# Last attend in split products, register loads ahead of the experts, and a new order of the engines' programs

## What was changed

1. attend of the last batch uses the split operands pts and vs like the other batches, and waits for their LO parts; the plain fp32 buffers v_last and p_last are gone. ScalarE's v_hi(7) moves from ahead of h_low(2) to behind pt_hi(7), and VectorE gets pt_lo(7) and v_lo(7).
2. On TensorE the register loads e0 to e7 = chosen(...) stand ahead of, and apart from, the expert products.
3. At the head, x_hi(1) and c_hi(1) come before wv_high on ScalarE, the addition of the two biases and rstd1(0) come before wv_low on GpSimd, and first_v(1) comes before scores(0) on TensorE. The tile warm is a quarter as wide, is cleared first, and is read four times over by a broadcast view.
4. The rest of all four programs has a new order; the stages are the same. New helpers (mc_first, mc_high, t_first, wv_high, mc_second, x1_low, mc_low, wv_low, bias_sum) only wrap the lines that stood in their place.

```diff
--- before.py
+++ after.py
@@ -80,7 +80,7 @@
         mask = sb("mask", [P, 2 * P])
         half_neg = sb("half_neg", [P, QT])
         ones_col = sb("ones_col", [P, 2])
-        warm = sb("warm", [P, 4 * P], bf16)
+        warm = sb("warm", [P, P], bf16)
 
         wq_sum = sb("wq_sum", [P, KD])
         wqc = sb("wqc", [P, KD, D])
@@ -105,9 +105,7 @@
         ts = sb("ts", [P, 2, KD, P], f32r)
         vs = sb("vs", [P, 2, 2, QT, D], f32r)
         prob = sb("prob", [P, SC])
-        v_last = wkT_sb
         z_last = wqT_sb
-        p_last = mc_f[:, :, :].rearrange("p k n -> p (k n)")[:, 0:SC]
         d_last = wqc[:, 0, :].rearrange("p (k a r) -> p k a r", k=KD, a=2)
         pts = sb("pts", [P, 2, SC], f32r)
...
             for done in ("pow_ok", "mask_ok", "id_ok"):
                 pool.wait_ge(q[done], 1)
-            pool.wait_ge(q["mc_f0"], 1)
-            pool.wait_ge(q["mc_f1"], 1)
-            pool.wait_ge(q["mc_hi"], 1)
-            sub_lo(mc[LO][:, :, :], mc_f[:, :, :], mc[HI][:, :, :], q["mc_lo"])
+
+            mc_low()
+            bias_sum()
             rstd1(0)
-            pool.wait_ge(q["wv_hi"], 1)
-            sub_lo(wvs[LO][:, :, :], wv_sb[:, :, :], wvs[HI][:, :, :], q["wv_lo"])
-            pool.wait_ge(conv_b_in, 16)
-            pool.wait_ge(base_b_in, 16)
-            g.tensor_tensor(bias8[:, :], conv8[:, :], base8[:, :], ALU.add).then_inc(q["bias8_ok"], 1)
-
+            wv_low()
             x_lo(2)
             rstd1(1)
+            rstd1(2)
...
                 act.wait_ge(q["v_ready"], b + 1)
                 if b >= 2:
                     act.wait_ge(q["o_ready"], b - 1)
-                copy_hi(v_last[:, :, :] if b == B - 1 else vs[:, b % 2, HI, :, :], v_ps[b], q["v_hi"])
+                copy_hi(vs[:, b % 2, HI, :, :], v_ps[b], q["v_hi"])
 
             def exps(b):
 
@@ -406,7 +413,7 @@
                 act.wait_ge(q["pt_ready"], b + 1)
                 if b >= 1:
                     act.wait_ge(q["o_ready"], b)
-                copy_hi(p_last[:, :] if b == B - 1 else pts[:, HI, :], ps_s[:, 0:SC], q["pt_hi"])
+                copy_hi(pts[:, HI, :], ps_s[:, 0:SC], q["pt_hi"])
...
             for k in range(KD):
                 act.dma_start(wkT_sb[:, k, :], wkT[k * P:(k + 1) * P, :]).then_inc(wk_in[k], 16)
-            act.wait_ge(q["mc_ready"], 1)
-            copy_hi(mc_f[:, 0, :], mc_ps[0], q["mc_f0"])
-            act.wait_ge(q["mc_f0"], 1)
-            act.wait_ge(q["mc_f1"], 1)
-            copy_hi(mc[HI][:, :, :], mc_f[:, :, :], q["mc_hi"])
-            act.wait_ge(q["t_ready"], 1)
-            copy_hi(t_f[:, :, :], t_ps, q["t_f_ok"])
-            act.wait_ge(wv_in, 16)
-            copy_hi(wvs[HI][:, :, :], wv_sb[:, :, :], q["wv_hi"])
+
+            mc_first()
+            mc_high()
+            t_first()
             x_hi(1)
             c_hi(1)
+            wv_high()
+            v_hi(0)
             exps(0)
-            v_hi(0)
             t_hi(1)
             pt_hi(0)
-            u_hi(0)
             x_hi(2)
+            c_hi(2)
             v_hi(1)
-            c_hi(2)
             split_base_weights()
...
+            relu(0)
             z_squares(3)
-            v_hi(6)
+            relu(1)
+            exps(6)
             t_hi(7)
-            relu(0)
-            exps(6)
-            relu(1)
+            e2 = chosen(2)
             pt_hi(6)
-            e2 = chosen(2)
             select_down(2, e2)
+            e3 = chosen(3)
             z_hi(4)
-            e3 = chosen(3)
-            v_hi(7)
+            select_down(3, e3)
             h_low(2, e2)
-            select_down(3, e3)
             z_squares(4)
+            relu(2)
+            z_hi(5)
             exps(7)
-            z_hi(5)
-            relu(2)
             h_low(3, e3)
             z_squares(5)
             pt_hi(7)
-            relu(3)
+            v_hi(7)
             e4 = chosen(4)
             select_down(4, e4)
+            relu(3)
             e5 = chosen(5)
+            h_low(4, e4)
             select_down(5, e5)
-            h_low(4, e4)
             z_hi(6)
+            relu(4)
             h_low(5, e5)
             z_squares(6)
-            relu(4)
             z_squares(7)
             z_hi(7)
             e6 = chosen(6)
...
+            v.memset(warm[:, :], 0.0).then_inc(q["warm_ok"], 1)
             v.memset(ones_col[:, :], 1.0).then_inc(q["ones_ok"], 1)
-            v.memset(warm[:, :], 0.0).then_inc(q["warm_ok"], 1)
             v.memset(raw(hb[R:R + 4, :, :]), 1.0).then_inc(q["hone_ok"], 1)
...
+            mc_second()
             moments1(0)
-            dve.wait_ge(q["x_hi"], 1)
-            sub_lo(xs[:, 1, LO, :, :], xT_sb[:, 1, :, :], xs[:, 1, HI, :, :], q["x1_lo"])
+            x1_low()
             row_max(0)
+            moments1(1)
             c_lo(1)
+            discriminator()
+            t_lo(1)
+            pt_lo(0)
             v_lo(0)
-            discriminator()
-            pt_lo(0)
-            t_lo(1)
-            moments1(1)
             moments1(2)
             row_max(1)
             residual(0)
+            moments2(0)
+            v_lo(1)
...
+            h_lo(0)
             pt_lo(6)
             t_lo(7)
-            h_lo(0)
+            v_lo(6)
             z_lo(4)
+            h_sum(2)
             h_lo(1)
             row_max(7)
+            residual(6)
             finish(0)
-            h_sum(2)
-            residual(6)
-            finish(1)
             z_lo(5)
             h_lo(2)
+            inverse_sums(7)
+            moments2(6)
             h_sum(3)
-            moments2(6)
-            inverse_sums(7)
+            pt_lo(7)
+            v_lo(7)
             argmin(2)
-            finish(2)
+            finish(1)
             last_tile(0)
             last_tile(1)
             h_sum(4)
+            h_lo(3)
+            finish(2)
             z_lo(6)
-            h_lo(3)
             normalize_last()
             h_sum(5)
             finish(3)
+            argmin(3)
...
 
             def attend(b):
 
-                if b == B - 1:
-                    pe.wait_ge(q["pt_hi"], b + 1)
-                    pe.wait_ge(q["v_hi"], b + 1)
-                else:
-                    pe.wait_ge(q["pt_lo"], b + 1)
-                    pe.wait_ge(q["v_lo"], b + 1)
+                pe.wait_ge(q["pt_lo"], b + 1)
+                pe.wait_ge(q["v_lo"], b + 1)
                 if b >= 1:
                     pe.wait_ge(q["x2_ok"], QT * b)
                 for m, j, k, first, stop in ((0, 0, 0, True, True), (1, 1, 0, True, False), (1, 2, 1, False, True)):
-                    if b == B - 1:
-                        last = mm(o_ps[b][m], p_last[:, j * P:(j + 1) * P], v_last[:, k, :], first, stop)
-                        if stop:
-                            last.then_inc(q["o_ready"], 1)
-                    else:
-                        last = mm_split(o_ps[b][m], [pts[:, h, j * P:(j + 1) * P] for h in (HI, LO)],
-                                        [vs[:, b % 2, h, k, :] for h in (HI, LO)], first, stop)
-                if b < B - 1:
-                    last.then_inc(q["o_ready"], 1)
+                    last = mm_split(o_ps[b][m], [pts[:, h, j * P:(j + 1) * P] for h in (HI, LO)],
+                                    [vs[:, b % 2, h, k, :] for h in (HI, LO)], first, stop)
+                    if m == QT - 1 and stop or b == B - 1 and stop:
+                        last.then_inc(q["o_ready"], 1)
 
             def transpose_z(b):
                 pe.wait_ge(q["z_ok"], QT * (b + 1))
                 if b == 0:
                     pe.wait_ge(q["lossc_ok"], 1)
                 elif b == B - 1:
-                    pe.wait_ge(q["pt_hi"], B)
+                    pe.wait_ge(q["pt_lo"], B)
                     pe.wait_ge(q["t_lo"], B - 1)
                 else:
                     pe.wait_ge(q["z_sq"], KD * b)
@@ -1127,8 +1149,9 @@
 
 
             pe.wait_ge(q["warm_ok"], 1)
+            zeros = warm[:, :].rearrange("p (a n) -> p a n", a=1).broadcast_to((P, 4, P))
             for _ in range(WARM):
-                mm(ps_y[1][:, :], warm[:, 0:P], warm[:, :], True, True)
+                mm(ps_y[1][:, :], warm[:, :], zeros, True, True)
 
             for k in range(KD):
                 pe.wait_ge(wk_in[k], 16)
@@ -1139,8 +1162,8 @@
                         last.then_inc(q["mc_ready"], 1)
             first_t()
             first_v(0)
+            first_v(1)
             scores(0)
-            first_v(1)
             project_t(1)
             fold(0)
             transpose_p(0)
@@ -1149,80 +1172,88 @@
             scores(1)
             attend(0)
             project_t(2)
+            transpose_p(1)
             fold(1)
-            transpose_p(1)
             project_v(2)
             scores(2)
             attend(1)
             project_t(3)
+            project_v(3)
+            transpose_z(0)
             transpose_p(2)
-            transpose_z(0)
-            project_v(3)
+            fold(2)
             scores(3)
             attend(2)
```

(266 more changed lines are left out.)

4 lines of the change are left out of this document (2 added, 2 removed).

## The program it belongs to

```python
# attention: key = value = ctx, causal
q = einsum('bsd,dh->bsh', layernorm(x), w_q)
k = einsum('bsd,dh->bsh', ctx, w_k); v = einsum('bsd,dh->bsh', ctx, w_v)
attn = softmax(where(causal, einsum('bqh,bkh->bqk', q, k) / 16, -inf))
x = x + einsum('bqk,bkh->bqh', attn, v)
# feed forward on z = layernorm(x): a base product and one chosen expert per batch
base = einsum('btd,od->bto', z, base_W) + base_b
losses = (einsum('bd,ed->eb', (z*z).mean(1), inv_var)
          - 2 * einsum('bd,ed->eb', z.mean(1), mu * inv_var) + const) / D
idx = argmin(losses, axis=0)                     # expert of each batch
h = relu(einsum('btd,bdr->btr', z, down_W[idx]) + down_b[idx])       # r = 64
a = einsum('btr,brd->btd', h, up_W[idx]) + up_b[idx]
y = einsum('btd,bod->bto', a, conv_W[idx]) + conv_b[idx]
x = x + base + y
```

## Where the time went without the edit

| what | value |
|---|---|
| median of 3 runs | 91.35 us (91.17 to 91.75) |
| profiled execution, its own time | 92.13 us |
| profiled execution, its span | 90.3 us |
| TensorE matmul busy | 84.7 us (94%) |
| VectorE, ScalarE, GpSimd busy | 69.8 us (77%), 61.5 us (68%), 46.1 us (51%) |
| chain that ended last | TensorE 87%, VectorE 3%, ScalarE 3%, issue 2% |
| memset of warm, 128x256 words | 0.87 to 1.14 us |
| first TensorE instruction starts, last one ends | 1.20 us, about 87.3 us |

### Profiler output for the unedited kernel

How to read it: one execution, slowest core, us unless ns; L and a number is a source line. 1 busy time by engine, 2 the same in 40 slices (tenths; PEclk the granted TensorE clock), 3 DMA queues, 4 the chain that set the end, 5 groups by cost and what they waited for, 6 DMA issues and landing times.

```text
span 90.3 us, 2167 instructions
## 1 busy us (share of the span) xinstructions
PE 84.7 (94%) x634; PEld 75.5 (84%) x634; DVE 69.8 (77%) x224; ACT 61.5 (68%) x184; POOL 46.1 (51%) x79
## 2 busy tenths in 40 slices
PE   4999989999999999999999999999999898899960
PEld 1286867898899997999699999999999797799950
DVE  4415195898989999779897989999999598928580
ACT  2204819673786999695799799768989655997520
POOL 5001990089298868989949949858400543000000
PEclk9999999999999999999999999999999999999999
DMA  0999999999999940000000000550024020030336
GB/s 13 337 300 341 364 354 349 362 367 369 343 348 349 348 143 0 0 0 4 0 0 7 0 7 4 116 120 0 4 73 165 1 90 26 0 116 7 134 119 212
DMA packets 12874, 13.30 MB, mean 147 GB/s; under 512 B 1104, under 2 KB 12416, under 8 KB 12800
## 3 DMA queue, kind: packets, MB, share of 16 engines
q1 hardware_dynamic: 12576, 12.92, 44.8%
q10 hardware_dynamic: 288, 0.26, 0.8%
HBM read 10.53 MB, written 2.10 MB: 140 GB/s over the span
## 4 chain that ended last, share of the span: by engine, by line
PE 87%; DVE 3%; ACT 3%; issue 2%; DVEq 0%; ACTq 0%
PE ps_y L908 24%; PE ps_t L908 15%; PE ps_v L908 13%; PE ps_o L908 11%; PE ps_s L908 9%; PE ps_h L908 7%; PE ps_z L1024 3%; PE ps_s L988 3%; DVE xs L617 2%; PE ps_z L908 1%; ACT zs L468 1%; ACT t_f L370 1%; ACT xs L370 1%; ACT wvs L370 1%; DVE ha L711 0%
## 5 line engine op out<-in xcount | busy, mean ns | idle before, releaser
L908 PE MATMUL ps_t<-xs,mc 128*128 128x256 f32 x84 | 11.3, 284 | 0.3 <-DVE xs L617 0.3
L621 DVE BATCH_NORM_STATS2 stats<-x_sb 128x6 f32<-128x256 f32 x30 | 11.1, 409 | 0.5 <-DMA x_sb<-in_x 0.5
L908 PEld LDWEIGHTS ps_t<-xs,mc 128*128 128x128 f32 x84 | 10.5, 189 | 0.8 <-DVE xs L617 0.7
L253 POOL TENSOR_TENSOR xs<-xT_sb,xs 128x512 fp32r<-128x512 f32 x6 | 7.7, 1288 | 6.6 <-ACT xs L370 6.6
L908 PE MATMUL ps_v<-wvs,cs 128*128 128x256 f32 x72 | 10.1, 288 | 0.0
L908 PE MATMUL ps_y<-wbs,zs 128*128 128x256 f32 x72 | 9.5, 283 | 0.1
L908 PEld LDWEIGHTS ps_v<-wvs,cs 128*128 128x128 f32 x72 | 9.0, 189 | 0.0
L908 PEld LDWEIGHTS ps_y<-wbs,zs 128*128 128x128 f32 x72 | 8.7, 188 | 0.2
L908 PE MATMUL ps_o<-vs,pts 128*128 128x256 f32 x63 | 8.7, 282 | 0.0
L400 ACT ACTIVATE prob<-prob,nmax,rs 128x128 f32<-128x128 f32 x8 | 3.9, 492 | 6.8 <-DVE nmax L658 6.8
L292 POOL TENSOR_SCALAR z<-x_sb,negm,rs 128x256 f32<-128x256 f32 x14 | 7.7, 560 | 0.9 <-issue 0.5
(11 more groups left out here) (158 smaller groups left out, 220.9 us busy)
## 6 DMA issues: line engine op xcount, KB each, us to landing
xT_sb<-in_xT SPq DMA_DIRECT2D x8, 256.0 KB, 7.1
cT_sb<-in_ctxT SPq DMA_DIRECT2D x8, 256.0 KB, 7.1
x_sb<-in_x SPq DMA_DIRECT2D x8, 256.0 KB, 7.2
cw_sb<-in_conv_wT SPq DMA_DIRECT2D x4, 512.0 KB, 7.6
out<-x_sb SPq DMA_DIRECT2D x7, 256.0 KB, 2.1
up_sb<-in_up_aug SPq DMA_DIRECT2D x2, 260.0 KB, 6.1
dw_sb<-in_down_w SPq DMA_DIRECT2D x1, 512.0 KB, 8.6
ua<-ua SPq DMA_DIRECT2D x1, 512.0 KB, 4.5
```

What stands on the lines that cost most here:

```text
L253: g.tensor_tensor(lo, src, raw(hi), ALU.subtract).then_inc(done, 1)
L621: v.bn_stats(stats[:, b % 2, t, :], src[:, b, t, :]).then_inc(st_ok, 1)
L908: return t.matmul(dst, lhsT, rhs, start=start, stop=stop, skip_group_check=True)
```

## Expected

TensorE was taken to bound the kernel, with a matmul running 84.7 of 90.3 us. The terms 0.22 + 0.3 + 0.1 + 0.7 - 0.6 - 0.1 gave 0.6 us off 91.35, so 90.7 us, range 89.7 to 92.0.

## Timing with the edit

New time over old: 0.986, so faster.

The changed kernel took 90.15 us (median of 5 runs, 89.79 to 91.06) against 91.35 us, a ratio of 0.986 with a 95% interval of 0.981 to 0.990. The profiled execution took 91.06 us, its span 89.3 us against 90.3.

A forecast was written before the change was run, and what follows sets the result against it.

The forecast's parts named there:

- The start: Head: TensorE's 0.3 us wait for the LO part of x of batch 1 goes; the narrower memset gives 0.1 us.
- The tail's terms: Tail: 0.7 us back from waits at experts, 0.22 us less work, minus new waits of 0.6 and 0.1 us.
- TensorE bounds the kernel, so only its waits, its work and its start can pay: Whole kernel: TensorE runs matmuls 84.7 of 90.3 us, so gains come only from its waits, less work, earlier start.
- The waits of 0.7 and 0.3 us in front of experts shrink, 0.7 us back: Tail: the new order and earlier register loads shrink TensorE's waits in front of experts; 0.7 of 1.0 us counted.
- The earlier register loads: Tail: with the new order they shrink the waits in front of experts, 0.7 of 1.0 us together; no separate size.
- Attend of the last batch: 0.22 us less work, a new wait of about 0.6: Tail: split matmuls take 1.07 us against 1.29, but attend waits about 0.6 us on a longer path through ScalarE and VectorE.
- the wait at losses(4): Tail: a small new wait of 0.1 us, as only base(5) stands between transpose_z(7) and losses(4).

## Looking back

### Why the prediction was right on the time, and where its steps missed

The forecast was 90.7 us, 0.6 us off. The kernel took 90.15 us, 1.2 us off 91.35 (ratio 0.986, 0.981 to 0.990), which is inside the stated range of 89.7 to 92.0 us and twice the forecast gain. By the traces the parts did not come where they were forecast. The start was to give 0.4 us and gave 0.07 in the profiled pair. The tail's terms (0.7 from waits and 0.22 from less work, less 0.6 and 0.1 for new waits) made 0.2, and the tail gave 0.72. Nothing was forecast for the middle, and it gave 0.24. That the time fell inside the range is in part luck.

**The main cause.** TensorE is busy for 94% of the span, and the changed kernel saves 0.72 us in the last 25 us in front of the final expert (25.02 to 24.30 us) and 0.24 us in the middle. In the tail two things work together. First, the new order has attention of the last batch ahead of base(3) and base(4) behind expert(3), and VectorE makes the LO part of h of batch 3 before z_lo(6), the LO part of z of batch 6. Then neither expert(3) nor transpose_z(7) waits: down(5) to expert(3) fell from 1.37 to 0.53 us. With that one VectorE operation put back late the changed kernel's ratio rose from 0.987 to 1.000, the wait being 1.43 us. Second, the register loads stand ahead of larger products. With the loads put back in front of their experts the ratio rose to 1.003, and 1.78 us of idle time stood in front of four experts. Each is worth the whole gain inside the new order. Moved alone in the kernel before, the VectorE operation gained nothing (ratio 1.006), and neither did the loads (1.005), though two of these stood in bad places, behind short transposes. No run moved the last attend or base(4) alone, so their part is read from the traces.

**"TensorE bounds the kernel, so only its waits, its work and its start can pay": right.** The tail's length, whichever head was in front of it, was 25.02 us in both traces with the old tail and 24.28 to 24.32 us in four with the new one. What an engine in front delivers too late is added to that: 1.08 us in the kernel before with only its tail changed (ratio 1.007).

**"The waits of 0.7 and 0.3 us in front of experts shrink, 0.7 us back": too small, and wrong as a mechanism.** Both waits went, and the two places gave 1.22 us start to start. But I counted the 0.7 us as a wait that costs what it lasts. It did not. When only that wait was removed from the kernel before, by making the LO part of h of batch 3 ahead of z_lo(6), expert(3) started 0.43 us earlier and transpose_z(7), which stands directly behind it, 0.11 us, and the time did not fall. In the kernel before z of the last batch was ready at 77.57 us, and transpose_z(7) had begun at 77.62. VectorE had worked without idle time from 72.28 us until then, so the order of its two operations only decided which operand came last. In the changed kernel z is ready at 76.61 us and base(4) stands in between. Whether an earlier z alone would have done it, with z_lo(6) behind the normalisation, was not run.

**The earlier register loads, counted as the 0.3 us wait among the two above: the term most mis-sized.** I read 0.3 us from the kernel before, as that is the only wait of this kind that its profile names. A load itself takes about 0.3 us on TensorE's sequencer (median 0.306 us in the kernel before, in the changed one and in the changed one with its loads put back), and 0.15 us of register operations follow. What it costs TensorE depends on what TensorE still has to do when its sequencer comes to it: behind base products, scores or attend there was none (expert(0) at 64.67 us followed scores(7) at once), behind the losses' eight small products it was 0.3 to 0.7 us of idle TensorE, behind the four transposes of transpose_z(5) 0.57 us, behind the four matmuls of down(5) 0.17 us. The new order puts short pieces in front of experts 0, 1, 3 and 4, so with the loads left in front of their experts it exposed 1.78 us. The move of the loads bought back what the order would have cost. The Trainium skill says in "Perfetto Trace Analysis", section "Sequencer Loop", that a sequencer pushes engine instructions into a queue and executes control instructions itself. The gaps agree with it: they stand where little was queued. No run here shows the queue itself.

**"Attend of the last batch: 0.22 us less work, a new wait of about 0.6": right as a mechanism, both sizes a little smaller.** Attend with the piece behind it took 1.62 us start to start against 1.78, in the kernel before and in the changed one with the plain products put back, so 0.16 less, and TensorE idled 0.39 us in front of it (0.55 start to start), until VectorE had subtracted v's parts at 70.33 us. With the plain products put back in the changed kernel that wait went, the tail took 0.34 us less and the ratio was 0.981 (0.977 to 0.986). So by the traces this part of the change costs about 0.35 us. The times agree but do not prove it, as the intervals of 0.981 and of the changed kernel's 0.987 (0.982 to 0.992) overlap. The Trainium skill, "FP8 and Floating Point Precision", section "TensorE Precision Notes", has true fp32 as four passes through the array; here the plain product took 0.43 us (0.86 for two) and one split matmul 0.12 us (1.07 for nine), 3.6 times as much, so three matmuls in place of one save little, and both operands' LO parts have to be made first.

**"The start gives 0.4 us": not shown.** With the old start put back the ratio was 0.987 as with the new one, each to within half a per cent. TensorE's first instruction began 0.23 us earlier (0.97 against 1.20 us), but TensorE then waited 0.52 us for wqc, the query weights that VectorE scales and centres. The wait of 0.33 us for x's LO part did go. From the first projection to scores(1) five traces with the old start took 10.68 to 10.71 us and five with the new one 9.96 to 10.34. The sixth is the changed kernel's first trace: there TensorE waited 0.45 us for the value weights and 0.41 us for the conv weights, this piece took 11.29 us, and scores(1) began only 0.07 us earlier than in the kernel before. The part ahead of the first projection varies between executions by more than the change moves (the last section has the numbers): scores(1) began at 17.22 to 18.30 us with the old start and at 16.79 to 18.30 us with the new one. What the new start gives in the mean stays open.

**Not foreseen:** the wait in front of transpose_z(5) for z_squares(4) (+0.39 us start to start), and 0.24 us from the middle, which I did not look at and did not isolate. For the wait at losses(4), forecast as 0.1 us, base(5) with what stood behind it took 0.19 us longer start to start.

### What to carry to other kernels

On an engine that works through one program in order, a wait may be the shadow of another: before pricing it, look when the next piece's own operand is ready, and whether the engine that makes both has any idle time. Put a register load where a long piece of work is queued in front of it, not behind a short piece, and look again whenever the order changes. Parts of a reordering don't add up: undo each in the finished kernel as well as trying it alone in the old one, and be ready to find one part, here the split last attend, that the others are paying for.

### What the runs showed of the hardware that I had not expected

The first fp32 products, on the way to the combined weights, run at two speeds. There are four pairs of matmuls; the second and third of them, before and then after:

```profile
5.35 1.06 PE L908 MATMUL ps_o<-wkT_sb,wqc 128*128 128x256 f32 x2
6.21 0.65 PE L908 MATMUL ps_t<-wkT_sb,wqc 128*128 128x256 f32 x2
```

```profile
5.16 0.59 PE L937 MATMUL ps_o<-wkT_sb,wqc 128*128 128x256 f32 x2
5.59 0.59 PE L937 MATMUL ps_t<-wkT_sb,wqc 128*128 128x256 f32 x2
```

Start to start the second pair took 0.86 us before and 0.43 us after, a factor of two, as between the clock's levels of 1.2 and 2.4 GHz, although the granted clock stands at 1.00 for 4.0 to 7.4 us in both profiles. The clock is thus read from the durations here, and not from its own row. TensorE had run seven matmuls on zeros ahead of them in both. The slow pairs end at about 6.2 us before; after, all four pairs, from 4.66 us on, are fast. In a second trace of the same changed kernel all four were slow or nearly so, and from the first pair to the first projection it took 3.52 us, against 2.09 in its first trace and 3.05 in the kernel before. So the switch moves from execution to execution and is worth up to 1.4 us ahead of the first projection, and no run here tells what sets it.
